# Storing two node tables of a graph recommender in seven pieces, each as its bins become final

### What is the reference?

```python
N = emb.shape[0]                     # 12501 rows of 128
h = emb
acc = emb
for _ in range(LAYERS):              # 2
    h = jax.ops.segment_sum(adj_val[:, None] * h[adj_col], adj_row, num_segments=N)
    acc = acc + h
graph_item_embs = acc / (LAYERS + 1)
combined = graph_item_embs[items] + item_features[items]
seq_hidden = jnp.take_along_axis(combined, alias_inputs[..., None], axis=1)
...
sess_emb = jnp.sum(beta * seq_hidden, axis=1)
select = W_K * _l2norm(sess_emb)
scores = select @ _l2norm(graph_item_embs).T      # 1024 x 12501
```

### Which lines change?

Before, SyncE stores the whole of `acc` to `h1_rows` with one DMA once layer 1 is done, and VectorE makes `combined_rows` in seven combines once layer 2 is done, each stored by SyncE. Now ScalarE's queue issues both stores, seven pieces each. Tiles come in the order of bins, and in the last chunk a piece of seven bins is final, whatever the edges are, after 235 + 7 (q + 1) of the 288 adds: `final(q)` is 242, 249, 256, 263, 270, 277 and, for the last piece, 288. A piece of `acc` is stored when the count of adds in layer 1 has reached it. In layer 2 the last 16 quads of VectorE's loop (four before) are written out, and the six combines that become possible in them stand between their adds; the seventh stands behind the last add. ScalarE waits for the seven stores of layer 1 before it loads the features into `acc`, and it issues the seven stores of `combined_rows` ahead of its row squares.

```diff
+TAIL = 4
...
-        s_h1 = sem("layer1_done")
...
+        def final(q):
+            return TG[K - 1] + NB // PIECES * (q + 1) if q < PIECES - 1 else CAPS[K - 1]
...  (SyncE)
-            sp.wait_ge(s_h1, 1)
-            sp.dma_start(h1.rearrange("(b p) d -> p b d", p=P),
-                         acc.rearrange("p (b d) -> p b d", d=D)).then_inc(s_h1w, 16)
             for n in range(K, 2 * K):
                 count_landed(n)
-            comb_v = comb.rearrange("(b p) d -> p b d", p=P)
-            for q in range(PIECES):
-                w = NBLK // PIECES
-                sp.wait_ge(s_comb, q + 1)
-                sp.dma_start(comb_v[:, q * w:q * w + w, :],
-                             acc[:, q * w * D:(q + 1) * w * D].rearrange("p (b d) -> p b d", d=D)).then_inc(s_combw, 16)
...  (GpSimd)
                 if n == K:
-                    pool.wait_ge(s_h1w, 16)
+                    pool.wait_ge(s_h1w, 16 * PIECES)
...  (VectorE)
             dve.wait_ge(s_acc, ADDED + mm_base[K] * W)
-            dve.sem_inc(s_h1, 1)
             dve.wait_ge(s_emb, 16 * (PIECES + 1))
             dve.tensor_tensor(total, total, acc, ALU.add).then_inc(s_total, 1)
...
             loop(dve, L, lambda i: [select(i), [apply_turn(K, i * RING, h) for h in range(RING)]])
-            loop(dve, phases[K] // RING - 1, lambda i: [apply_turn(K, i * RING, h) for h in range(RING)], L)
-            for h in range(RING):
-                apply_turn(K, phases[K] - RING, h)
+            def combine(q):
+                w = NBLK // PIECES * D
+                at = slice(q * w, q * w + w)
+                dve.wait_ge(s_acc, ADDED + (mm_base[K] + pass_quads[K - 1]) * W + final(q))
+                dve.scalar_tensor_tensor(out=acc[:, at], in0=total[:, at], scalar=1.0 / 3, in1=acc[:, at],
+                                         op0=ALU.mult, op1=ALU.add).then_inc(s_comb, 1)
+            loop(dve, phases[K] // RING - TAIL, lambda i: [apply_turn(K, i * RING, h) for h in range(RING)], L)
+            dve.wait_ge(s_feat, 16 * (PIECES + 1))
+            made = 0
+            for h in range(TAIL * RING):
+                apply_turn(K, phases[K] - TAIL * RING, h)
+                while made < PIECES - 1 and final(made) <= (QUADS[K - 1] - TAIL * RING + h + 1) * W:
+                    combine(made)
+                    made += 1
             dve.wait_ge(s_sel, 1 + ST * L)
             dve.wait_ge(s_hot, mm_base[K + 1])
             dve.wait_ge(s_acc, ADDED + mm_base[K + 1] * W)
             dve.sem_inc(s_l2, 1)
-            dve.wait_ge(s_feat, 16 * (PIECES + 1))
-            w = NBLK // PIECES * D
-            for q in range(PIECES):
-                at = slice(q * w, q * w + w)
-                dve.scalar_tensor_tensor(out=acc[:, at], in0=total[:, at], scalar=1.0 / 3, in1=acc[:, at],
-                                         op0=ALU.mult, op1=ALU.add).then_inc(s_comb, 1)
+            combine(PIECES - 1)
...  (ScalarE)
-            act.wait_ge(s_h1w, 16)
+            def store_piece(dst, q, s):
+                w = NBLK // PIECES
+                act.dma_start(dst.rearrange("(b p) d -> p b d", p=P)[:, q * w:q * w + w, :],
+                              acc[:, q * w * D:(q + 1) * w * D].rearrange("p (b d) -> p b d", d=D)).then_inc(s, 16)
+            for q in range(PIECES):
+                act.wait_ge(s_acc, ADDED + mm_base[K - 1] * W + final(q))
+                store_piece(h1, q, s_h1w)
+            act.wait_ge(s_h1w, 16 * PIECES)
             act.wait_ge(s_total, 1)
             load_table(acc, x["feat"], s_feat, K)
+            for q in range(PIECES):
+                act.wait_ge(s_comb, q + 1)
+                store_piece(comb, q, s_combw)
             act.wait_ge(s_l2, 1)
```

More of the change, by code:

```diff
@@ L89 @@
 assert (NBLK - RA) % RB == 0
+assert NB % PIECES == 0 and (TAIL * W * RING >= CAPS[-1] - TG[-1] - NB // PIECES) and PIECES > 1
 assert OB <= 2 * NG and OB == 5 * OG and NBLK % PIECES == 0 and ST % 2 == 0
@@ L414, in merged @@
                 rank_rest(k + 2)
+        CONSTS, CLEARED, ADDED = 11, 4, 9
+        def final(q):
+            return TG[K - 1] + NB // PIECES * (q + 1) if q < PIECES - 1 else CAPS[K - 1]
         def load_edges(eng, k):
@@ L542, in _ @@
                         ).then_inc(s_seq[par][l // GL], 16)
-        CONSTS, CLEARED, ADDED = 11, 4, 9
         @block.vector
```

### Where does the old version spend its time?

How to read it: one execution, slowest core, us unless ns; L and a number is a source line. 1 busy time by engine, 2 the same in 40 slices (tenths; PEclk the granted TensorE clock), 3 DMA queues, 4 the chain that set the end, 5 groups by cost and what they waited for, 6 DMA issues and landing times.

```text
span 4361.8 us, 84188 instructions
## 1 busy us (share of the span) xinstructions
PE 3109.2 (71%) x20541; PEld 2680.3 (61%) x20542; DVE 3371.1 (77%) x10606; ACT 1532.9 (35%) x4535; POOL 2805.6 (64%) x2771
## 2 busy tenths in 40 slices
PE   5959957994898499766455655556666664688888
PEld 4949957884888499665455555555555553354544
DVE  7979998999899899886677777777666666465665
ACT  5938915880795299200000000000000004454543
POOL 0067666667666767677577777777777774775640
PEclk9979988997999799998788888888888887798999
DMA  0011111111111111142432212212212123599983
GB/s 10 0 31 47 44 41 36 42 40 40 40 43 43 35 39 44 47 116 53 112 95 52 53 52 53 53 52 53 53 52 53 53 53 90 52 120 117 129 130 145
DMA packets 150478, 263.20 MB, mean 60 GB/s; under 512 B 48559, under 2 KB 101086, under 8 KB 145086
## 3 DMA queue, kind: packets, MB, share of 16 engines
q0 software_dynamic: 88000, 180.40, 22.6%
q1 hardware_dynamic: 32290, 64.70, 3.9%
q10 hardware_dynamic: 29916, 14.86, 1.2%
HBM read 195.73 MB, written 64.05 MB: 60 GB/s over the span
## 4 chain that ended last, share of the span: by engine, by line
POOL 28%; DVE 25%; issue 19%; PE 16%; DMA 8%; DVEq 4%; POOLq 0%; ACT 0%; ACTq 0%; SPq 0%
POOL arena L523 24%; DVE arena L752 7%; DMA scores<-arena 6%; PE ps_app L1085 5%; POOL arena L539 4%; DVE arena L720 4%; DVE arena L590 3%; DVE arena L675 3%; PE ps_val L1047 3%; PE ps_rank L1021 2%; PE ps_idx L1044 2%; DVE arena L682 2%; PE ps_app L1129 2%; DVEq L720 1%; DVEq L726 1%
## 5 line engine op out<-in xcount | busy, mean ns | idle before, releaser
L1085 PE MATMUL ps_app<-arena 128*128 x11520 | 1651.6, 305 | 829.8 <-SPq L434 369.4
L1085 PEld LDWEIGHTS ps_app<-arena 128*128 128x128 f32 x11520 | 1542.4, 216 | 935.9 <-issue 933.2
L523 POOL DMA_INDIRECT arena<-in_emb,arena x1175 | 1291.2, 1099 | 808.1 <-issue 346.2
L752 DVE TENSOR_TENSOR arena<-arena,ps_app 128x256 f32 x2880 | 1190.9, 414 | 495.4 <-PE ps_app L1085 474.2
L523 POOL DMA_INDIRECT arena<-h_rows,arena x1175 | 1117.2, 951 | 393.0 <-issue 389.9
L720 DVE TENSOR_SCALAR arena<-iota_r,arena 128x256 f32<-128x256 f32 x2880 | 1200.2, 418 | 117.9 <-issue 107.8
L1232 ACT ACTIVATE arena<-arena 125x128 bf16<-125x128 bf16 x3360 | 1061.9, 572 | 132.7 <-DVE arena L673 132.3
L1276 ACT ACTIVATE arena<-arena 128x128 f32 x70 | 20.6, 295 | 1865.7 <-ACTq L1269 1864.2
L1047 PE MATMUL ps_val<-arena 125*128 125x288 bf16 x3600 | 640.8, 287 | 0.0
L539 POOL DMA_INDIRECT arena<-combined_rows,idx x400 | 387.9, 970 | 212.2 <-issue 115.2
L1044 PE MATMUL ps_idx<-arena 125*128 125x288 bf16 x2400 | 495.5, 288 | 19.7 <-ACT arena L1232 19.3
(11 more groups left out here) (196 smaller groups left out, 2233.9 us busy)
## 6 DMA issues: line engine op xcount, KB each, us to landing
scores<-arena SPq DMA_DIRECT2D x32, 1280.0 KB, 21.1
arena<-in_emb,arena POOLq DMA_INDIRECT x1175
arena<-h_rows,arena POOLq DMA_INDIRECT x1175
scores<-arena SPq DMA_DIRECT2D x8, 1130.5 KB, 23.1
arena<-combined_rows,idx POOLq DMA_INDIRECT x400, 14.6
h_rows<-arena SPq DMA_DIRECT2D x1, 6272.0 KB, 23.6
combined_rows<-arena SPq DMA_DIRECT2D x7, 896.0 KB, 8.7
arena<-in_emb ACTq DMA_DIRECT2D x6, 896.0 KB
```

Source lines behind the costliest of these rows:

```text
L523: pool.indirect_dma_start(out=gath[:, at:at + D], out_offset=None, in_=table[:, :], in_offset=bass.IndirectOffsetOnAxis(ap=idx_s[:, TG0[k] ...
L752: ins = dve.tensor_tensor(part, part, ps_app[n][:, u, :], ALU.add)
L1085: ins = pe.matmul(ps_app[b][:, u, r * P:r * P + P], hot[:, b, u, r * P:r * P + P], gath[:, bass.ds(offs[u], D)], start=True, stop=True)
```

### How long did it take before?

| | |
|---|---|
| time, median of 3 runs (lowest, highest) | 4361.36 us (4354.12, 4364.51) |
| the profiled execution: own time, span | 4363.56 us, 4361.8 us |
| TensorE matmuls, busy | 3109.2 us (71%) |
| VectorE busy | 3371.1 us (77%) |
| ScalarE busy | 1532.9 us (35%) |
| GpSimd busy | 2805.6 us (64%) |
| share of the chain that ended last | GpSimd 28%, VectorE 25%, issue 19%, TensorE 16%, DMA 8% |

### What was predicted before the run?

The prediction took GpSimd's gathers to set the pace behind both seams, where they wait for table stores. Its terms, 17.5 + 18.5 - 6 = 30 us off 4361, gave 4331 us, range 4320 to 4346.

### Faster or slower?

About level: a run takes 0.43% less time than it did.

The changed kernel takes 4341.09 us, the median of 6 runs (4337.89 to 4347.32), against 4360.38 us (4354.12 to 4365.98, 6 runs) before: a ratio of 0.9957, 95% interval 0.9944 to 0.9970. That is faster by 19 us, inside the forecast range, and 10 us above the forecast time.

A forecast was written before the change was run, and what follows sets the result against it.

The forecast's parts named there:

- the 6 us that the forecast took off for losses: Over both seams: 3 us for early combines on VectorE in the tail, 3 us for later row squares and shared DMA engines.
- The layer 1 store in pieces shortens the wait for it by 17.5 us: Start of layer 2: the first gather's wait for layer 1's table falls from 24.7 to about 7 us, 17.5 us less.
- GpSimd paces layer 2, so a head start of its gathers moves what follows: Behind both seams: GpSimd sets the pace, about 1.22 us a gather, so an earlier first gather moves all that follows.
- VectorE still adds the tables meanwhile; the gathers run ahead, and that costs nothing: Start of layer 2: VectorE is busy until about 2143, but gathers run ahead into their ring, at no expected cost.
- The six early combines cost VectorE 12 us in a tail where it has room, so 3 us are lost: Tail of layer 2: 12 us of combines on VectorE, idle 18 of 52 us there; 3 us counted as lost.
- At the second seam, from the last add of layer 2 to the first session gather, one combine, one store of 5.5 us and a start of 1.1 us remain, 18.5 us less: End of layer 2: a 2.0 us combine, 5.5 us store and 1.1 us start replace 27.3 us, 18.5 us less.
- The stores slow the last gathers: with the later row squares, 3 us: Both seams: stores share DMA engines with the last gathers, and ScalarE's row squares start later; 3 us lost together.

### Why was the prediction right, and about 10 us too high in its gain?

The forecast was 4331 us (4320 to 4346), faster with a chance of 0.88; the measured time is 4341 us, 19 us faster than before instead of 30. The main cause of what was gained: GpSimd's session gathers start 11.3 us behind the last add of layer 2 instead of 27.5, because six of the seven pieces of the sessions' table are combined and stored by then. The main cause of what is missing: VectorE's table add and its combines, which read two SBUF tables, hold GpSimd's gathers for 7.2 + 8.0 us in the layer that these gathers pace. With the second input of both taken from PSUM (which leaves out what that table holds), at the same lengths and with the same stores, no gather was held and the kernel took 4331.24 us, a ratio of 0.9929 (0.9916 to 0.9943). The time stayed inside the range although this loss of 15.2 us was in no term; the 6 us that the forecast took off for losses were counted for other causes, so that part was luck.

- *The layer 1 store in pieces shortens the wait for it by 17.5 us.* Right: the first gather of layer 2 starts 5.9 us behind the last add instead of 24.8, that is 18.9 us.
- *GpSimd paces layer 2, so a head start of its gathers moves what follows.* Right: with only the layer 1 store cut into pieces, the stretch from the last add of layer 1 to that of layer 2 fell from 1511.8 to 1501.0 us and the time by 12 us (ratio 0.9970, 0.9958 to 0.9982).
- *VectorE still adds the tables meanwhile; the gathers run ahead, and that costs nothing.* This step failed. The gather that was issued beside the 13.2 us table add took 8.16 us instead of 0.94 and ended 0.81 us behind the add. Before, no gather ran beside that add, since all waited for the store; the change moved them under it. A hold of this kind stood in the trace of before: in layer 1 a gather beside VectorE's 24.66 us scan took 25.25 us.
- *The six early combines cost VectorE 12 us in a tail where it has room, so 3 us are lost.* The term was put on the wrong engine (the tail being the last 55 us of layer 2). Five of the combines of 2.02 us met a gather and held it until 0.81 or 0.82 us behind their end, 8.0 us together on GpSimd, which had no room. With the early combines alone, layer 2 took 1520.6 us instead of 1511.8. VectorE's own share shows only once the gathers are free: with the second input taken from PSUM the last add came 17.2 us behind the start of the last gather, with two combines of 2.0 us between, instead of 13.0 before: some 4 us, near the 3 that were counted.
- *At the second seam, from the last add of layer 2 to the first session gather, one combine, one store of 5.5 us and a start of 1.1 us remain, 18.5 us less.* 16.2 us less was measured. The last piece landed faster than reckoned, in 4.7 us, but the first session gather also waits for the count that frees the session buffers, and that count stands in VectorE's queue behind 28 row squares. Before, the store was so late that these were done about 4 us ahead of its landing. With the count moved ahead of the squares the seam fell from 11.3 to 8.1 us.
- *The stores slow the last gathers: with the later row squares, 3 us.* No such loss can be made out. From the start of the last gather of layer 1 to its last add the traces have 11.3 and 13.0 us without early stores beside it, and 12.0 to 13.5 us with them. In the tail of the changed kernel the gathers' data landed 2.8 us behind their issue in the median, against 2.5 us in the stretch ahead of the tail; the difference does not show in the time. With the second input taken from PSUM, gathers took 0.94 us on GpSimd beside the same stores.

So the sum came out as 18.9 us for the first wait and 16.2 for the second, less 15.2 for held gathers: 19.9 us, where 19.3 were measured. Three smaller differences between the traces nearly cancel. Layer 1 ended 1.2 us later. Layer 2 from last add to last add is only 0.4 us shorter where 18.9 - 15.2 = 3.7 would be due: the gathers that were not held took 2.2 us more in sum, and the stretch from the last gather to the last add 1.1 us more. From the first session gather to the end it is 5 us less; this last part varied from 692 to 703 us over all the kernels that ran, without order, so it is not put down to the change. The cause of these three stays open.

The Trainium skill, "SBUF — State Buffer", section "Who interferes with whom", says that "a DVE instruction with two SBUF inputs contends with a GpSimd instruction that reads SBUF". The runs agree: held with two SBUF inputs (8.16 us), not held with one SBUF and one PSUM input of the same length (0.94 us). The same section tells of a probe in which a `tensor_tensor` did not stall DMA that GpSimd issues; here one did, for an indirect gather, whose indices lie in SBUF, and the measurement decides.

### What carries over to other kernels?

When a transfer is moved off the path so that an engine can start sooner, look at what the other engines do in the stretch into which that start moves: here GpSimd's gathers moved under a 13.2 us VectorE instruction that they had never met. Work that "fits into an idle engine" must be priced on the engine that paces the stretch, and where GpSimd issues gathers, a VectorE instruction with two SBUF inputs costs GpSimd about what is left of it when the gather starts (7.2 us of a 13.2 us add, 1.2 to 2.0 us of the 2.0 us combines); one of the same length with an input in PSUM cost nothing here. Such holds can be looked for in the trace before a change: a gather of 25.25 us stood there beside a scan. And look for counts that other engines wait for and that stand behind unrelated work in a queue: they cost nothing until the wait ahead of them is cut.

### What did the runs show of the hardware?

A gather of GpSimd that met VectorE's table add or a combine, each with two inputs in SBUF, was held until 0.81 or 0.82 us behind their end, which is most of its own 0.94 us; beside the same instructions with one input in PSUM it took 0.94 to 1.11 us. In layer 1 VectorE's scan of 24.66 us held one until 0.75 us behind its end. That an unbroken row of 49 narrow instructions holds it like one long instruction (11.87 us, to 1.09 us behind the last) had not been expected; one gather that began 0.86 us into a row of seven was let through (1.03 us), and why is open. Between layer 2's usual instructions of 0.41 us, which read one table in SBUF and one in PSUM or a table and a scalar, gathers ran at 0.94 to 1.05 us in the kernel before.
